# Attention with an expert layer: the weight scan on four buffers and a batch ahead, the clears in the last eight batches

## The diff under test

The scan gets all four staging buffers, each with semaphores of its own. It runs in batches 1 to 8 in place of 0 to 7; the first two pieces of a batch are issued at the end of the batch before, the other two where they were. The folding of the maxima and the scales made from them come one batch later. No clear is issued in batches 0 to 7, and two in each of batches 8 to 15, one where the clear was and one after the fourth transpose of the next batch.

```diff
@@ sizes, tiles and semaphores @@
     PIECE_NB = NB // 2
     PIECES = 32 // PIECE_NB
+    SCAN0 = 1
...
-            wpiece = stage[:, 0:2, :]
+            wpiece = stage[:, :, :]
...
-            piece_in = [event(f"piece_in{i}", per=PIECES // 2, step=16) for i in range(2)]
-            piece_done = [event(f"piece_done{i}", per=PIECES // 2, credit=1) for i in range(2)]
+            piece_in = [event(f"piece_in{q}", step=16) for q in range(PIECES)]
+            piece_done = [event(f"piece_done{q}", credit=1) for q in range(PIECES)]
@@ SyncE @@
                 def pieces(n, which):
                     for q in which:
-                        i = q % 2
-                        piece = n * (PIECES // 2) + q // 2
-                        value = held(sp, at(piece_done[i], n, q // 2 - 1))
+                        piece = (n - SCAN0) * (PIECES // 2) + q // 2
+                        value = held(sp, at(piece_done[q], n - SCAN0, -1))
                         sp.wait_ge(consts, 1)
-                        sp.wait_ge(piece_done[i], value)
-                        if i == 0:
-                            dst, src = wpiece[:, 0, :], w1_rows[ds(piece * P, P), :]
+                        sp.wait_ge(piece_done[q], value)
+                        if q % 2 == 0:
+                            dst, src = wpiece[:, q, :], w1_rows[ds(piece * P, P), :]
                         else:
-                            dst = wpiece[:, 1, :].rearrange("p (r d) -> p r d", r=4)
+                            dst = wpiece[:, q, :].rearrange("p (r d) -> p r d", r=4)
                             src = w2_rows[ds(piece * (4 * P), 4 * P), :].rearrange("(r p) d -> p r d", p=P)
-                        sp.dma_start(dst, src).then_inc(piece_in[i], 16)
+                        sp.dma_start(dst, src).then_inc(piece_in[q], 16)
...
+                def clear(k):
+                    sp.dma_start(
+                        acc_rows[ds(k, 1)].rearrange("o p j d -> p (o j) d"),
+                        zeros[:, :].unsqueeze(1).to_broadcast([P, NT, D])).then_inc(zero_out, 16)
+
+                def body(n, s1, s2, load, load2, scan, ahead, wipe, nxt):
...
                     if s1:
                         turn(n, HALF)
                         store_rows(n, 0)
-                    if scan:
-                        pieces(n, range(2))
                     if load:
...
                     if nxt:
                         turn(n + 1, 0)
                         turn(n + 1, 1)
-                    if s1:
-                        sp.dma_start(
-                            acc_rows[ds(n, 1)].rearrange("o p j d -> p (o j) d"),
-                            zeros[:, :].unsqueeze(1).to_broadcast([P, NT, D])).then_inc(zero_out, 16)
+                    if wipe:
+                        clear(2 * n - NB)
                     if nxt:
                         turn(n + 1, 2)
                     if s2:
                         store_mix(m, 0)
                     if nxt:
                         turn(n + 1, 3)
+                    if ahead:
+                        pieces(n + 1, range(2))
+                    if wipe:
+                        clear(2 * n - NB + 1)
                     if s2:
                         store_mix(m, 1)
 
                 for j in range(HALF):
                     turn(0, j)
-                for lo, hi, s1, s2, load, load2, scan in [
-                        (0, LAG, True, False, True, False, True), (LAG, PIECE_NB, True, True, True, True, True),
-                        (PIECE_NB, NB - 2, True, True, True, True, False),
-                        (NB - 2, NB - 1, True, True, False, True, False), (NB - 1, NB, True, True, False, True, False),
-                        (NB, NB + LAG - 1, False, True, False, True, False),
-                        (NB + LAG - 1, NB + LAG, False, True, False, False, False)]:
+                for lo, hi, s1, s2, load, load2, scan, ahead, wipe in [
+                        (0, SCAN0, True, False, True, False, False, True, False),
+                        (SCAN0, LAG, True, False, True, False, True, True, False),
+                        (LAG, PIECE_NB, True, True, True, True, True, True, False),
+                        (PIECE_NB, PIECE_NB + SCAN0, True, True, True, True, True, False, True),
+                        (PIECE_NB + SCAN0, NB - 2, True, True, True, True, False, False, True),
+                        (NB - 2, NB - 1, True, True, False, True, False, False, True),
+                        (NB - 1, NB, True, True, False, True, False, False, True),
+                        (NB, NB + LAG - 1, False, True, False, True, False, False, False),
+                        (NB + LAG - 1, NB + LAG, False, True, False, False, False, False, False)]:
                     if hi - lo == 1:
                         if lo == NB - 2:
-                            for i in range(2):
-                                sp.wait_ge(piece_done[i], at(piece_done[i], PIECE_NB - 1, PIECES // 2 - 1))
+                            for q in range(PIECES):
+                                sp.wait_ge(piece_done[q], at(piece_done[q], PIECE_NB - 1))
                             for r in range(4):
                                 sp.dma_start(staged(r), part_src(0, r)).then_inc(part_in[r], 16)
-                        body(lo, s1, s2, load, load2, scan, lo < NB - 1)
+                        body(lo, s1, s2, load, load2, scan, ahead, wipe, lo < NB - 1)
...
@@ GpSimd @@
-                    if n == PIECE_NB:
+                    if n == PIECE_NB + SCAN0:
...
@@ VectorE @@
                 def piece(n, q):
-                    i = q % 2
-                    dve.wait_ge(piece_in[i], at(piece_in[i], n, q // 2))
-                    v.tensor_reduce(piece_max[:, i, ds(n * (PIECES // 2) + q // 2, 1)], wpiece[:, i, :],
-                                                     AX.X, ALU.max, apply_absolute_value=True).then_inc(piece_done[i], 1)
+                    dve.wait_ge(piece_in[q], at(piece_in[q], n - SCAN0))
+                    v.tensor_reduce(piece_max[:, q % 2, ds((n - SCAN0) * (PIECES // 2) + q // 2, 1)], wpiece[:, q, :],
+                                                     AX.X, ALU.max, apply_absolute_value=True).then_inc(piece_done[q], 1)
...
-                        if n < PIECE_NB and j % 2 == 1:
+                        if SCAN0 <= n < PIECE_NB + SCAN0 and j % 2 == 1:
...
                 for n in range(NB):
                     if n == 1:
                         offsets()
-                    if n == PIECE_NB:
+                    if n == PIECE_NB + SCAN0:
                         fold_scales()
-                    if n == PIECE_NB + 1:
+                    if n == PIECE_NB + SCAN0 + 1:
                         weight_scales()
                     body(n, n >= LAG, n < NB - 1)
```

More of the change, by code:

```diff
@@ L550, in store_mix @@
                         x2ring[:, ds(m % 2, 1), h * HALF:(h + 1) * HALF, :].rearrange("p o j d -> p (o j) d")).then_inc(mix_out[h], 16)
-                def body(n, s1, s2, load, load2, scan, nxt):
+                def clear(k):
[3 more added lines that the diff above has]
+                def body(n, s1, s2, load, load2, scan, ahead, wipe, nxt):
                     m = n - LAG
@@ L620, in _ @@
                         with sp.Fori(lo, hi) as n:
-                            body(n, s1, s2, load, load2, scan, True)
+                            body(n, s1, s2, load, load2, scan, ahead, wipe, True)
                 value = held(sp, at(zero_out, NB - 1))
@@ L1030, in fold_scales @@
                 def fold_scales():
-                    for i in range(2):
-                        dve.wait_ge(piece_done[i], at(piece_done[i], PIECE_NB - 1, PIECES // 2 - 1))
+                    for q in range(PIECES):
+                        dve.wait_ge(piece_done[q], at(piece_done[q], PIECE_NB - 1))
                     v.tensor_reduce(ewmax[:, :, :], piece_max[:, :, :].rearrange("p a (e h) -> p a e h", h=2),
```

## What the kernel has to compute

```python
xn = layernorm(x)                                   # x: 16 batches of 1024 rows, 256 features, float32
Q, K, V = xn @ Wq.T + bq, xn @ Wk.T + bk, xn @ Wv.T + bv       # 16 heads of 16
Q, K = elu(Q) + 1, elu(K) + 1
KV, Ksum = einsum('bshd,bshe->bhde', K, V), K.sum(axis=1)
Z = 1 / (einsum('bshd,bhd->bsh', Q, Ksum) + 1e-6)
att = einsum('bshd,bhde,bsh->bshe', Q, KV, Z).reshape(x.shape) @ Wo.T + bo
probs = softmax(xn @ gate_w).transpose(0, 2, 1)     # 8 experts
g, m = top_k(probs, 256)                            # the 256 rows of a batch that each expert takes
h = gelu(xn[m] @ w1[e]) @ w2[e]                     # w1: 8 x 256 x 1024, w2: 8 x 1024 x 256
out = x + att + scatter_add(zeros, m, g * h).astype(bfloat16)
```

## Baseline

| what | value |
|---|---|
| median of three runs | 2032.63 us (2028.5 to 2034.15) |
| the profiled execution, its own time | 2034.29 us |
| its span in the profile | 2032.5 us |
| TensorE (PE) busy | 1913.8 us, 94% |
| VectorE (DVE) busy | 1311.2 us, 65% |
| ScalarE (ACT) busy | 1229.0 us, 60% |
| GpSimd (POOL) busy | 1025.3 us, 50% |
| HBM read, written | 185.61 MB, 100.66 MB |

### Its profile

One profiled execution on the slowest core, in us unless ns is written; L12 is line 12 of the kernel. 1 busy time (PEld: TensorE's weight loads), 2 busy tenths in 40 slices (PEclk: granted clock), 3 DMA queues, 4 the chain that ended last, 5 costly groups with the idle time before them and its releaser, 6 DMA issues.

```text
span 2032.5 us, 39422 instructions
## 1 busy us (share of the span) xinstructions
PE 1913.8 (94%) x13728; PEld 1289.4 (63%) x13728; DVE 1311.2 (65%) x2598; ACT 1229.0 (60%) x1959; POOL 1025.3 (50%) x904
## 2 busy tenths in 40 slices
PE   3999989999998999999999999999999999999974
PEld 2566556666666666666666666666666666666643
DVE  5677887878764777765577886555555555555535
ACT  3766656667663666666665666666666666666632
POOL 4454354554533554554555545555454545555432
PEclk7999999999999999999999999999999999999987
DMA  6897885766744555555656667566666666666676
GB/s 166 217 257 199 226 227 172 187 177 180 210 130 122 126 119 115 134 120 117 161 147 168 163 156 173 148 162 168 159 177 150 178 153 164 166 158 173 185 154 197
DMA packets 449036, 338.38 MB, mean 166 GB/s; under 512 B 224645, under 2 KB 430474, under 8 KB 448906
## 3 DMA queue, kind: packets, MB, share of 16 engines
q1 hardware_dynamic: 382474, 252.79, 44.6%
q0 software_dynamic: 49152, 67.14, 17.9%
q10 hardware_dynamic: 17280, 16.78, 2.5%
HBM read 185.61 MB, written 100.66 MB: 141 GB/s over the span
## 4 chain that ended last, share of the span: by engine, by line
PE 56%; DMA 3%; POOL 3%; issue 2%; DVE 2%; SPq 2%; ACT 1%; POOLq 0%; ACTq 0%; DVEq 0%
PE pY L1674 28%; PE pH L1660 28%; POOL acc L1500 2%; SPq L223 2%; DMA stage<-in_w 2%; DMA xg<-table,idx 1%; POOL xg L217 1%; DVE yo L1575 1%; DVE hid L1562 0%; DMA acc<-yo,idx 0%; ACT hid L1520 0%; DVE lmix L1593 0%; ACT gel L1517 0%; DMA lacc<-acc 0%; POOL idx L212 0%
## 5 line engine op out<-in xcount | busy, mean ns | idle before, releaser
L1674 PE MATMUL pY<-w2s,hid 128*128 128x256 f16 x6144 | 757.2, 273 | 22.0 <-DVE hid L1562 18.7
L1660 PE MATMUL pH<-xgT,w1s 128*128 128x512 f16 x3072 | 749.7, 380 | 4.4 <-PEq L319 4.4
L1674 PEld LDWEIGHTS pY<-w2s,hid 128*128 128x128 f16 x6144 | 600.2, 98 | 205.8 <-DVE hid L1562 21.6
L1500 POOL DMA_INDIRECT acc<-yo,idx x256 | 415.5, 1623 | 556.3 <-DVE yo L1575 497.7
L1562 DVE SCALAR_TENSOR_TENSOR hid<-gel,cur,hid 128x512 f16<-128x512 f32 x512 | 382.5, 747 | 379.2 <-ACT hid L1520 315.9
L1517 ACT ACTIVATE gel<-pH,cur 128x512 f32<-128x512 f32 x512 | 350.1, 684 | 395.8 <-PE pH L1660 356.6
L1660 PEld LDWEIGHTS pH<-xgT,w1s 128*128 128x128 f16 x3072 | 301.5, 98 | 261.0 <-issue 9.0
L1520 ACT ACTIVATE hid<-gel,cur 128x512 f16<-128x512 f32 x512 | 369.6, 722 | 16.8
L217 POOL DMA_INDIRECT xg<-table,idx x256 | 285.1, 1114 | 113.6 <-issue 60.3
L1172 PE MATMUL pP<-wkv,xT 128*128 128x512 f16 x768 | 191.1, 386 | 0.0
L683 POOL TENSOR_SCALAR xm<-xring,moments 128x256 f32<-128x256 f32 x128 | 130.6, 1031 | 82.4 <-DVE xhl L941 75.4
(11 more groups left out here) (190 smaller groups left out, 1922.8 us busy)
## 6 DMA issues: line engine op xcount, KB each, us to landing
stage<-in_w SPq DMA_DIRECT2D x160, 512.0 KB, 5.7
xring<-in_x SPq DMA_DIRECT2D x16, 1024.0 KB, 6.5
x2ring<-in_x SPq DMA_DIRECT2D x16, 1024.0 KB, 7.7
table<-xhl SPq DMA_DIRECT2D x32, 512.0 KB, 4.0
acc<-zeros SPq DMA_DIRECT2D x16, 1024.0 KB, 5.1
mix<-x2ring SPq DMA_DIRECT2D x32, 512.0 KB, 2.8
fmix<-mix SPq DMA_DIRECT2D x48, 256.0 KB
facc<-acc SPq DMA_DIRECT2D x48, 256.0 KB
```

Of the source, the lines that this page charges most:

```text
L1500: g.indirect_dma_start(acc, bass.IndirectOffsetOnAxis(ap=idx[q][:, s:s + 1], axis=0), yo[i][:, s, :], None, compute_op=ALU.add).then_inc(a ...
L1660: last = t.matmul(pH[hc % 4][:, :], w[:, aw, c, hc * P:(hc + 1) * P], xgT[i][:, ad, c, :], start=k == 0 and c == 0, stop=k == 2 and c == D ...
L1674: last = t.matmul(pY[s // 2][:, s % 2, :], hid[:, hc % 4, ad, s * P:(s + 1) * P], w[:, aw, hc, :], start=hc == 0 and k == 0 and s % 2 == 0 ...
```

## Measured

Faster: a run takes 1.0% less time than it did.

The changed kernel takes 2011.72 us (median of four runs, 2002.51 to 2014.12), the kernel before, with one run more than above, 2030.57 us: a ratio of 0.9897, with a 95% interval from 0.9878 to 0.9916. That is 19 us between the medians and 21 us by the ratio; the forecast was 2024 us, and its range ended at 2017.

A forecast was written before the change was run, and what follows sets the result against it. In the attention stage TensorE bounds the time, fed by VectorE. Gains of 9 us (batches 3 to 7) and some 2 us (batches 0 to 2), less 1.5 and 1 us, make 8.5 us off 2032.6: 2024 us, range 2017 to 2031.

The forecast's parts named there:

- VectorE's standstill for the pieces: Attention stage, batches 6 and 7: VectorE waits 3.09 and 2.77 us before the first reduction; earlier issue removes this.
- the whole 2.6 to 4.6 us: Attention batches 4, 6 and 7: excess over scanless batch 10, all taken as time in which TensorE is not fed.
- The term for the scan's batches once the pipeline is full: Attention stage, batches 3 to 7: about 1.8 us gained in each, 9 us in sum.
- the term for batches 0 to 2: Attention stage, batches 0 to 2: some 2 us gained in sum.
- Batch 8 was to lose 1.5 us to its scan: Attention stage, batch 8, before at 35.00 us: gets a scan and loses 1.5 us.
- The clears were to cost 1 us in the last eight batches: Attention stage, last eight batches: eight later clears of 1 MB can delay the transposes, costing 1 us in sum.
- The strongest way to the other side: Last eight attention batches: clears delay transposes 1.5 us each; reductions, not waits, cost; about 2042 us; slower by over 0.3%: 0.09.
- The second stage was to be untouched: Expert stage, which follows the attention stage: no change in its time.

## Looking back

### Why the prediction was right in direction and too small

The main cause of the measured outcome is the earlier issue of each batch's first two weight pieces. Before, they were issued so shortly before VectorE came to reduce them (in batch 6 2.1 us before, against 11.6 us now) that VectorE, in order, stood still for 35.7 us in sum; with the change it stands 4.2 us. With all of the change but the early issue, the kernel took 2035.2 us, 1.0010 of the kernel before (0.9992 to 1.0028). With the early issue on the two old buffers it took 2011.6 us (0.9908, from 0.9882 to 0.9934), like the changed kernel itself (0.9897). Each of the other parts can be left out, one at a time, without losing the gain: with one clear in each batch again the ratio stayed at 0.9881, with the scan in batches 0 to 7 again at 0.9895. And they do not give it: the clears moved alone gave 0.9997, the scan shifted alone 1.0007. The early issue with none of the other three parts was not run, so that it suffices by itself is inferred.

Point by point (a batch's gate is its first gate subtraction on VectorE, and its step runs from there to the next batch's gate):

- That VectorE's standstill for the pieces is what holds TensorE up in the scan's batches, and that the early issue takes it away, was right. TensorE's waits for VectorE in the first 330 us fell from 20.8 to 8.4 us. The prediction took the whole 2.6 to 4.6 us by which a scanning batch is longer for time in which TensorE is not fed. By the rows that it cites, TensorE itself was busy 1.0 to 1.3 us longer in those batches, which leaves 1.3 to 3.7 us. TensorE's busy time is part of the gain too: it fell by 7.0 us of the 21.5 us.
- The term for the scan's batches once the pipeline is full, put at 9 us for batches 3 to 7, was of the right kind and a quarter too small: from the gate of batch 2 to that of batch 7 the gain is 12.06 us. VectorE's standstills for pieces between these gates sum to 19.5 us before and 1.7 us after. The stretches that hold the first reductions of batches 6 and 7 went from 39.5 and 39.8 us to 36.35. VectorE's four reductions of 1.2 us each remain, and cost little: a step that has them is 1 us longer than the 35.3 us (176.60 / 5) of one without.
- The step that failed is the size of the term for batches 0 to 2, "some 2 us". Up to the gate of batch 2 the gain is 10.95 us, five times that. The prediction gives no working for it, and the waits that it quotes, 3.09 and 2.77 us, are of batches 6 and 7. Up to the gate of batch 2 the standstills were 3.74, 3.19, 5.38, 1.39 and 2.50 us, 16.2 us of the 35.7, with the two longest of all among them; in the changed kernel they are 2.5 us there. TensorE stopped behind them: it was busy for 2.08 of 4 us from 72 to 76 us, and the granted clock of that stretch was 0.70. All these waits stood in the trace beforehand. For each us of standstill removed the gain was 0.80 us up to the gate of batch 2 and 0.68 us from there to batch 7, so it is mainly their sum that was overlooked. That the early ones cost a little more because the second half of the attention is not there yet to fill the gaps is argued from the program, and no run shows it.
- Batch 8 was to lose 1.5 us to its scan and lost 1.99.
- The clears were to cost 1 us in the last eight batches and cost nothing: the steps of batches 10 to 14 take 176.60 us with two clears each, 176.96 with one. The strongest way to the other side, transposes held up by the clears and a cost of the reductions rather than of the waits, failed in both halves: from 305 to 510 us the transposes land in a median of 3.8 us, against 3.9 before.
- The second stage was to be untouched, and is: the lead of 21.3 us at batch 15's gate is the 21.5 us between the spans.

How the 8.0 us of batch 0's step divide between leaving the scan out of that batch and issuing the pieces early is only bounded. With the shift alone the step fell from 30.72 to 27.41 us; with the early issue and the scan still in batch 0, to 24.86; with both to 22.69. The shift's part does not survive in the total, since batch 8 takes on what batch 0 sheds: with the shift alone batch 7's step, which reaches into batch 8, grew from 34.35 to 40.41 us.

The Trainium skill's page "DMA: Bandwidth & Descriptors", section "Rules for kernel authors", says to issue a DMA early, compute, and wait on its semaphore late. This case's traces agree: taking the early issue alone back out of the changed kernel cost about 23 us (2011.7 to 2035.2 us). The skill's "Perfetto Trace Analysis", section "Optimization Strategy", says that consistent bubbles on the engine that should be saturated can mean too little memory for the next tile, buffer count included. Here the bubbles were consistent and the buffers were not the reason: four buffers without the early issue gave 2035.2 us, two with it 2011.6 us. The page says only "can".

### What to carry to other kernels

When an in-order engine waits for a load, look first at when the load is issued, and only then at how many buffers there are: on a queue that executes in program order, the place of the issue sets how early it can start, and a spare buffer that nobody fills earlier is worth nothing. The trace tells the two apart: where buffers are too few, the issuing queue waits for the buffer's reader, and in the kernel before SyncE shows no such wait. Sum such waits over all their instances from the trace, the first iterations on their own: here 16.2 of 35.7 us lay before the gate of batch 2. Work that is merely moved from a crowded stretch to a later one, such as the clears and the shifted scan here, need not change the time at all.

### What the runs showed of the hardware that I had not expected

Once the batches had begun, TensorE's granted clock fell three times in the kernel before, each time after TensorE had waited. Windows of 4 us (length, busy times, granted clock, DMA share, GB/s):

```profile
48.00:52.00 4.00, 3.13 (x16) 1.77 (x17) 1.83 (x7) 1.68 (x4) 4.00 (x4) 0.71 0.87 236
52.00:56.00 4.00, 4.00 (x26) 2.20 (x25) 1.85 (x3) 2.80 (x8) 1.84 (x3) 0.86 1.15 272
72.00:76.00 4.00, 2.08 (x7) 1.42 (x8) 3.69 (x15) 2.04 (x5) 0.04 (x1) 0.70 1.04 322
76.00:80.00 4.00, 4.00 (x30) 2.20 (x28) 3.20 (x8) 2.81 (x6) 3.92 (x4) 0.88 0.83 192
...
256.00:260.00 4.00, 2.56 (x18) 2.10 (x19) 3.32 (x10) 0.93 (x2) 4.00 (x5) 0.74 1.13 361
260.00:264.00 4.00, 4.00 (x31) 2.70 (x30) 4.00 (x9) 1.96 (x5) 3.85 (x7) 0.84 0.99 319
```

The means of 0.70 to 0.88 mix stretches at the full 2.4 GHz with stretches at 1.2 GHz. Ahead of the first dip TensorE had waited 2.77 us for a transposed tile, in the second it waited 2.82 us and in the third 2.54 us for VectorE. A wait of that length did not always do it: after waits of 2.51 us (up to 217.91 us) and 2.54 us (up to 297.27 us) the clock stayed at 1.00.

The changed kernel shows no dip. Its clock column alone does not prove that, since it reads 1.00 even at the start of the program, where six of the 128x512 matmuls of the projection took 2.77 us; but every later group of six takes 1.45 to 1.47 us, where in the three dips of the kernel before such groups took 2.20, 2.26 and 2.25 us. The clock's shortfall over the six windows sums to 5.1 us of full-speed work at most, an estimate (4 us times 0.29, 0.14, 0.30, 0.12, 0.26 and 0.16), and TensorE's busy time fell by 7.0 us in all. So up to a quarter of the whole gain is matmuls that ran at the lower clock after a stall, which a sum of idle times does not show. The Trainium skill's page "TensorE: Matmul & The Clock Gate", section "HAM oscillation — how this bites in real kernels", tells of waits for DMA that drop the clock to its half rate; the first dip agrees with it in kind, and the other two came after waits for VectorE.

A DMA share that rises from 0.66 to 0.76 in a stretch whose TensorE is busy for 173 of 177 us cost nothing measurable: in those steps of batches 10 to 14 the transposes landed in a median of 3.5 us, against 3.6 before the change.
